# Products of the identity with itself in TensorE's waits, in the second and third layer of a conditioned sequence model

### What does this kernel compute?

```python
def layer(x, c):                         # c: (4, 144)
    sh1, sc1, g1, sh2, sc2, g2 = split(silu(c) @ W_ada + b_ada, 6)
    q, k, v = heads((ln(x) * (1 + sc1) + sh1) @ W_qkv + b_qkv)
    # third layer only: q, k = ln(q) * g_q, ln(k) * g_k
    o = softmax(q @ k.T * 9 ** -0.5) @ v
    x = x + g1 * (o @ W_proj + b_proj)
    h = ln(x) * (1 + sc2) + sh2
    # second layer: top 2 of 4 experts, weighted by a softmax of their logits
    return x + g2 * (gelu(h @ W1 + b1) @ W2 + b2)

def rotation(x, cond):
    U, _ = qr(P)                         # P: (144, 64)
    R = expm(skew(silu(cond) @ W.T + b)) # (4, 64, 64)
    z = x @ U
    return x + (z @ R - z) @ U.T
```

### What was edited?

`keep_clock` puts `n` products of the 128x128 identity with itself into a PSUM slot that has been taken and not yet written; the slot's own products overwrite them and nothing reads them. In the second layer's turns (u = 5 to 8) and the third's (u = 9 to 12) they stand ahead of the transposes of the maxima, the projection, q and k (second layer's turns only), one pair of scores, the transposes of the MLP's input, the gate's logits, and two of the rotation's jobs. For `qk_of`, the gate's logits and the rotation's jobs, the slot is now taken before the wait for the inputs and not behind it; in `scores` the products stand between the takes of the pair's two slots.

```diff
+    IDLE_JOBS = {("tay", 6): 8, ("vqt",): 12}
+
+    def idle_at(u):
+
+        if u <= B:
+            return {"s": {}, "t3": 0, "nm": 0, "proj": 0, "qk": 0}
+        if u <= 2 * B:
+            first = u == B + 1
+            return {"s": {(1, 0): 8 if first else 2}, "t3": 2 if first else 8, "nm": 6, "proj": 4, "qk": 2}
+        return {"s": {(1, 2): 4} if u == NU - 2 else {}, "t3": 6, "nm": 4, "proj": 4, "qk": 0}
...
+            def keep_clock(into, n):
+
+                for _ in range(n):
+                    mm(into, ident[:, :], ident[:, :], start=True, stop=True)
...
-            def transposed(name, src, n):
+            def transposed(name, src, n, idle=0):
 
                 d = d_take(name)
+                keep_clock(d[:, 0:P], idle)
                 if src is xh:
                     pe.wait_ge(xh_ready, NT * (n + 1))
...
-                used(pe, ("t1", u))
                 c = CH[L]
                 for j, (lo, hi) in enumerate(QKJ[L]):
                     name = ("qk", u, j)
                     d = d_take(name)
+                    if j == 0:
+                        keep_clock(d[:, 0:P], idle)
+                        used(pe, ("t1", u))
...
-                d = [d_take(name) for name in names]
+                d = [d_take(names[0])]
+                keep_clock(d[0][:, 0:P], idle)
+                d.append(d_take(names[1]))
...
-            def maxima(u):
+            def maxima(u, idle=0):
                 name = ("nm", u)
                 d = d_take(name)
+                keep_clock(d[:, 0:P], idle)
                 used(pe, ("s", u, H - 2))
...
+                d = d_take(name)
+                if name in IDLE_JOBS:
+                    keep_clock(d[:, 0:P], IDLE_JOBS[name])
                 if kind == "ut":
                     pe.wait_ge(up_in, 16 * (DR - 1))
...
-                d = d_take(name)
                 dd = d[0:DR, :]
...
-                transposed(("t3", u), xh, LN_ORDER.index((2, u)))
+                transposed(("t3", u), xh, LN_ORDER.index((2, u)), idle)
                 if L == 1:
+                    name = ("gl", u)
+                    d = d_take(name)
+                    keep_clock(d[:, 0:P], 2)
                     used(pe, ("t3", u))
                     pe.wait_ge(m_in[L], M_IN[L])
-                    name = ("gl", u)
-                    d = d_take(name)
...
-            def projection(u):
+            def projection(u, idle):
                 name = ("proj", u)
                 d = d_take(name)
+                keep_clock(d[:, 0:P], idle)
                 pe.wait_ge(oT_done, OG * (u + 1))
```

More of the change, by code:

```diff
@@ L1670, in input_transposed, with qk_of @@
                 transposed(("t1", u), xh, LN_ORDER.index((1, u)))
-            def qk_of(u):
+            def qk_of(u, idle=0):
                 L = u // B
@@ L1721, in deviations, with scores @@
                     d_give(last, name)
-            def scores(u, h):
+            def scores(u, h, idle=0):
                 i = u % NQ
@@ L1912, in rotate, with mlp_input @@
                 d_give(last, name)
-            def mlp_input(u):
+            def mlp_input(u, idle):
                 L = u // B
-                transposed(("t3", u), xh, LN_ORDER.index((2, u)))
+                transposed(("t3", u), xh, LN_ORDER.index((2, u)), idle)
                 if L == 1:
+                    name = ("gl", u)
+                    d = d_take(name)
+                    keep_clock(d[:, 0:P], 2)
                     used(pe, ("t3", u))
                     pe.wait_ge(m_in[L], M_IN[L])
-                    name = ("gl", u)
-                    d = d_take(name)
                     for k in range(NT):
@@ L1995, in _ @@
             for u in range(NU + 1):
+                idle = idle_at(u)
                 for g in range(H // 2):
@@ L2002, in _ @@
                         if u + 1 < NU:
-                            for h in scores_at(u, g, i)[::2]:
-                                scores(u + 1, h)
+                            for k, h in enumerate(scores_at(u, g, i)[::2]):
+                                scores(u + 1, h, idle["s"].get((g, i), 0) if k == 0 else 0)
                         if u >= 1:
@@ L2016, in _ @@
                     if g == 1 and u >= 1:
-                        mlp_input(u - 1)
+                        mlp_input(u - 1, idle["t3"])
                     if u == NU and g == 1:
@@ L2028, in _ @@
                     if g == H // 2 - 1 and u + 1 < NU:
-                        maxima(u + 1)
+                        maxima(u + 1, idle["nm"])
                     if u + 3 < NU and g == norm_at(u)[1]:
@@ L2038, in _ @@
                 if u < NU and norm_at(u)[1] == H // 2:
-                    projection(u)
+                    projection(u, idle["proj"])
                 if u + 3 < NU and norm_at(u)[1] == H // 2:
@@ L2042, in _ @@
                 if u + 3 < NU:
-                    qk_of(u + 3)
+                    qk_of(u + 3, idle["qk"])
                 if u < NU and norm_at(u)[1] < H // 2:
-                    projection(u)
+                    projection(u, idle["proj"])
                 if u == NU - 1:
```

### Where does the old version spend its time?

The page is one execution under the profiler, slowest core; times in us unless marked ns, Lnnn a source line. Parts: engine busy times, 40 slices in busy tenths (PEclk is TensorE's granted clock), DMA queues, the critical chain, the costliest instruction groups (busy, mean ns, idle before and its releaser), DMA issues.

```text
span 667.2 us, 11082 instructions
## 1 busy us (share of the span) xinstructions
PE 461.7 (69%) x3478; PEld 279.6 (42%) x3478; DVE 451.7 (68%) x1410; ACT 318.7 (48%) x454; POOL 272.8 (41%) x659
## 2 busy tenths in 40 slices
PE   2535966745736747567956987797699566886876
PEld 1302423413413424335744654475367433554544
DVE  7465687878878877766477665667675767647362
ACT  1312532623624525526837773593668275263521
POOL 6310156666656565555442552354235525101100
PEclk9755556756757857767977996698779779679999
DMA  7530621610200101102000020011002000100000
GB/s 197 154 89 1 195 81 44 205 50 7 74 15 28 55 0 55 28 0 81 2 2 0 4 78 2 0 40 44 1 0 69 14 1 29 54 1 1 2 10 27
DMA packets 47515, 29.04 MB, mean 44 GB/s; under 512 B 6036, under 2 KB 45534, under 8 KB 47332
## 3 DMA queue, kind: packets, MB, share of 16 engines
q1 hardware_dynamic: 46486, 27.90, 14.5%
q10 hardware_dynamic: 972, 0.44, 0.4%
HBM read 22.28 MB, written 5.94 MB: 42 GB/s over the span
## 4 chain that ended last, share of the span: by engine, by line
PE 38%; DVE 26%; issue 15%; POOL 11%; ACT 5%; DMA 2%; SPq 2%; ACTq 1%; POOLq 0%; DVEq 0%
PE A L1942 11%; PE D L1965 7%; DVE nm L1208 3%; PE O L1772 3%; PE D L1733 3%; DVE sc L1218 3%; PE A L1947 2%; DVE xh L1142 2%; DVE vb L1410 2%; DVE Pt L1273 2%; PE D L1977 2%; POOL qsc L799 2%; POOL qsc L804 2%; DVE cut L1093 2%; DVE nm L1220 2%
## 5 line engine op out<-in xcount | busy, mean ns | idle before, releaser
L1003 ACT ACTIVATE PT<-A 128x1024 f32<-128x1024 f32 x96 | 98.1, 1022 | 75.9 <-PE A L1758 75.5
L1942 PE MATMUL A<-h2T,W 128*128 128x256 f32 (+1 forms) x240 | 91.1, 474 | 0.4
L1733 PE MATMUL D<-KS,QS 54*128 54x256 bf16 x384 | 45.6, 320 | 62.4 <-DVE nm L1208 57.2
L929 ACT CAST sc<-D 128x512 bf16<-128x512 f32 x96 | 55.8, 584 | 69.2 <-PE D L1733 69.0
L797 POOL TENSOR_SCALAR qsc<-vb 64x1 f32<-64x1 f32 x64 | 19.3, 302 | 162.1 <-DVE vb L1410 162.1
L1208 DVE TENSOR_REDUCE nm<-D 128x2 bf16<-128x512 f32 x96 | 66.3, 691 | 24.6 <-PE D L1733 23.8
L1772 PE MATMUL O<-PT,V 128*32 128x256 f32 x768 | 66.1, 466 | 6.4 <-DVE ob L1239 5.9
L751 POOL TENSOR_TENSOR rstd<-ve,mhalf 128x2 f32<-128x2 f32 x24 | 16.9, 703 | 88.3 <-DVE ve L1134 88.3
L1942 PEld LDWEIGHTS A<-h2T,W 128*128 128x128 f32 (+1 forms) x240 | 42.5, 223 | 23.1 <-issue 18.2
L1733 PEld LDWEIGHTS D<-KS,QS 54*128 54x128 bf16 x384 | 14.9, 101 | 86.4 <-issue 54.8
L959 ACT ACTIVATE G<-A 128x1024 f32<-128x1024 f32 (+1 forms) x48 | 33.4, 701 | 30.6 <-PE A L1947 29.7
(11 more groups left out here) (277 smaller groups left out, 995.8 us busy)
## 6 DMA issues: line engine op xcount, KB each, us to landing
parts_scratch<-parts SPq DMA_DIRECT2D x36, 144.0 KB
QS<-parts_scratch SPq DMA_DIRECT2D x144, 36.0 KB
KS<-parts_scratch SPq DMA_DIRECT2D x132, 36.0 KB
W<-in_L_cond_w_dram SPq DMA_DIRECT2D x10, 288.0 KB
gates<-gates_scratch SPq DMA_DIRECT2D x3, 576.0 KB, 5.3
W<-in_L_cond_W_dram SPq DMA_DIRECT2D x1, 1134.0 KB
WF<-in_L_cond_w_dram SPq DMA_DIRECT2D x5, 216.0 KB
x<-in_x_dram SPq DMA_DIRECT2D x4, 144.0 KB, 3.6
```

The lines of the kernel that those rows point to most:

```text
L929: release(nc.scalar.copy(sc[:, h // 2, :, :], D(name)[:, :].rearrange("p (n k) -> p n k", n=NT)), name)
L1003: release(nc.scalar.activation(PT[:, n % NPT, :, :], A(name)[:, :, :], ACT.Exp, scale=SCALE), name)
L1733: last = mm(d[e][:, k * T:(k + 1) * T], QS[i][rows, h // 2, k * P:(k + 1) * P], KS[i][rows, h // 2, :], start=True, stop=True)
L1942: mm(o, W1[L][:, e, c * P:c * P + rows], h2T[:, :], start=True, stop=False)
```

### How fast was the old version?

| | |
|---|---|
| time, median of 3 runs | 670.33 us |
| profiled execution | 668.94 us, span 667.2 us |
| TensorE busy (weight loads) | 461.7 us, 69% (279.6 us) |
| VectorE, ScalarE, GpSimd busy | 451.7, 318.7, 272.8 us |
| mean granted TensorE clock | 0.766 |
| chain that ended last, by engine | PE 38%, DVE 26%, issue 15%, POOL 11%, ACT 5% |

### What was predicted before the run?

No engine full at the turns: one chain through VectorE, ScalarE, GpSimd and TensorE, TensorE's links at the low clock. 670.3 - 13 (4 x 3.2), nothing for the other places, gives about 657 us; 647 to 667 us eight times in ten.

### Did it help?

Slower: a run takes 0.57% more time than it did.

The changed kernel took 673.5 us (median of 6 runs, 672.4 to 676.1) against 670.1 us (6 runs); ratio 1.0057, 95% interval 1.0039 to 1.0075. The profiled execution has a span of 672.1 us after 667.2 us. The kernel before falls by itself into two groups of times, 668 to 672 and 674 to 678 us; in the three later sessions, each on another chip, 8 of 25, 1 of 14 and 18 of 19 of its runs were in the longer one and its median was 670.8, 669.5 and 676.0 us, so ratios are read within one session.

The account below looks back on a forecast made before the run.

Parts of the forecast that it names:

- the 3.2 us per turn for the waits for data: Second layer's turn ends, products ahead of maxima and projection: full clock gives back 3.2 us each over four turns, 13 us.
- The size of a product: Each added product, half an fc1 product's columns: 0.11 us at the high clock, 0.21 us at the low.
- The place behind a slot wait: Ahead of the MLP input's transposes: eight products cost 0.9 to 1.7 us, about paid back by fc1's sooner clock; counted nothing.
- The third layer, "a microsecond or two": Third layer, clock already high in its last part: jobs with 8 and 12 products may win or lose that; counted nothing.
- The way to the slower side: Clock falls in the holes anyway; about 52 products behind slot waits cost 11 us more: 681 us; chance of slower 0.08.

### Why was the prediction wrong?

The prediction was 657 us, 13 us faster; the kernel became 0.6% slower.

**The main cause.** The products ahead of the transposes of the MLP's input in the second layer made it slower. With these 26 products alone left out, the kernel took 665.8 us, 0.9948 of before (0.9930 to 0.9966); with them 673.5 us, 1.0057 of before. They act in two ways. They lengthen their own four turns by 2.7 us in all. And with them the third layer's first turn takes 57.6 us, without them 51.4 us, although its own instructions are the same: q and k, the products ahead of Vq's transposes (one of the rotation's jobs) and the values behind them then meet the low clock (1.06, 5.49 and 1.93 us against 0.59, 2.94 and 1.07 us). The turn behind it gives 1.4 us of this back (34.6 against 36.0 us).

**The step that failed first: the 3.2 us per turn for the waits for data.** The prediction took the busy time of TensorE at the low clock at the end of a turn, 6.35 us in 8 us, as time on the chain, halved it, and counted that for four turns, 13 us. The clock did stay high for the projection in most turns (1.25 us for 2.26 us). But the transposes behind the projection wait for GpSimd's rstd (the factor of the layer normalisation), which comes at the end of a step of the rotation's QR. GpSimd's timeline at the end of the turn of u=5, before and after the change:

```profile
344.71 0.70 POOL L751 TENSOR_TENSOR rstd<-ve,mhalf 128x2 f32<-128x2 f32 x1
```

```profile
344.75 0.70 POOL L763 TENSOR_TENSOR rstd<-ve,mhalf 128x2 f32<-128x2 f32 x1
```

It did not move there, and of the 1.1 us by which the projection ended sooner 0.70 us became a wait; in three of the four turns that wait was 0.70 or 0.71 us. At the end of the next turn q and k still ran at the low clock (1.06 us). With the products in these places and the few ahead of the scores and the gate's logits alone, the second layer's four turns became 3.5 us shorter, not 13 us. The prediction did not say what ends the wait behind the projection, on another engine.

**The size of a product.** The prediction estimated 0.11 us at the high and 0.21 us at the low clock from the time of two fc1 instructions. But those two instructions are one product: a float32 product is two instructions here (328 for 164). Eight products delayed the transposes by 3.24 us in one turn, 0.41 us each at the low clock, and twelve took 2.94 us at the high one, 0.25 us each: twice the estimate. So they left holes of 1.04 and 1.25 us ahead of the maxima and the projection, not 1.9 and 1.4 us.

**The place behind a slot wait.** This part was right: the 2.80 us ahead of those transposes end with a free slot, and the products come behind it. But the prediction let a sooner clock for fc1 pay for them. It paid for part: the four turns are 0.5, 0.7, 1.3 and 0.2 us longer with them than without. With the products of this place and of the two jobs of the rotation alone, and none at the end of a turn, it paid for little: the turns were 12 us longer than before and the kernel took 688.9 us.

**The third layer, "a microsecond or two".** The prediction let its jobs win or lose that much and counted nothing. Its first turn grew by 5.6 us, more than the whole loss. Two things have to come together. Without its own fourteen products ahead of a Taylor job and of the transposes the turn took 52.0 us and the kernel 670.2 us, though q and k still ran at the low clock (1.06 us); with these kept and the second layer's 26 taken away, 51.4 us. Taking away only eight of the 26, or all but eight, left it at 56.6 us, in a session on another chip. The twelve products ahead of Vq's transposes, which also stand behind a slot wait, are not to blame: without them the turn was 57.8 us.

**The way to the slower side** that the prediction named, products behind slot waits on the chain, put at 681 us and given 0.08, was right in these products. Its condition, that the clock falls in the holes ahead of the projection all the same, did not come (1.25 us), and the larger part of the loss lay in a turn that it did not name.

**What stays open.** Why the clock falls at just those places of the third layer's first turn is not settled. That it hangs on the products of the turn just ahead was tested, on one chip, and fell. That it hangs on the moment at which the turn begins was not shown: the short turn that this idea allowed when only eight of the 26 products stayed did not come, and the turn took 56.6 us where it began 526.0 us into the span and 51.4 us where it began at 526.7 us. The Trainium skill, "TensorE: Matmul & The Clock Gate", section "What's actually happening", says that the monitor behind the clock does not start anew with the kernel, so that the point of change varies from run to run. The two groups of times of the kernel before would fit that; no run shows that it is their cause. With all products at zero and only the slots taken earlier, the turns up to u=9 were those of before, and then the same 250 instructions took 31.0 us at a clock of 0.79, against 27.8 us at 1.00 in the trace of the kernel before.

### What carries over to other kernels?

A product that is to hold the clock belongs in front of a wait for data, with its slot already free; here that made the second layer's turns 3.5 us shorter. Behind a slot wait it is work on the chain, and it can be paid at the low clock: behind a hole of 2.75 us eight products took 3.41 us. Before counting a faster engine's time as won, follow the chain one wait further and ask which engine ends the next wait. And judge each group of such products alone and together with the others: here one group of 26 turned 665.8 into 673.5 us, most of it in a turn in which none of them stands.

### What did the runs show of the hardware?

- A hole of the same length lets the clock fall in one run and not in another: behind 2.90 us the same 24 instructions took 2.94 us in one kernel and 5.49 us in another. A hole of 1.86 us ahead of a late projection left it high, one of 1.87 us ahead of an earlier one did not find it high.
- The clock of the last three stretches alone made 6.8 us between the trace of the kernel before and that of the kernel with only the slots taken earlier, about as much as lies between the two groups of times of the kernel before. In the third layer's last turns the products ahead of the transposes stand before a wait for data (0.51 and 1.23 us of it were left in the change). The change and the five experiments that kept all its products there took 28.7 us, each of them, from the last projection but one to the last; without those ahead of the transposes it was 30.6 us, without any products 31.0 us in one trace and, in the kernel before, 27.7 us in another.
- The Trainium skill, "TensorE: Matmul & The Clock Gate", section "Loop structure matters more than you think", says that TensorE goes cold where a long wait for a DMA stands between matmuls. The traces agree for a long wait for VectorE (values at 1.93 us behind Vq's wait of 5.99 us, 1.07 us elsewhere). But a higher mean clock is not a shorter time: the change raised it from 0.766 to 0.807 and lost 0.6%.
